# Attention scores of two units issued together behind the weighing, and a copy on VectorE one unit sooner

## The diff under test

`score_pair` issues both units of a pair one behind the other, after `weigh(t - 2)`, with one wait for the older exponentials. `unit` gives the two units of a pair different pairs of heads (so they lie in four row tiles), and different key blocks: the even unit never needs a correction, the odd one always does. `weigh` waits once for both units of its pair, and takes each head's keys and values block from its own unit. VectorE's `take_out` comes at unit 2 of a group instead of unit 3, so in front of that pair's correction and not behind it. The side steps "logits", "back" and "values" of TensorE are cut in two halves, in two successive steps.

```diff
             i = u // 2 % KB
-            return u // (4 * KB) % G4, u // (2 * KB) % QC, i // 2 + i % 2 * (KB // 2), u % 2
+            i, qc, diagonal = u // 2 % KB, u // (2 * KB) % QC, u % 2
+            return u // (4 * KB) % G4, qc, i // 2 + (qc if diagonal else 1 - qc) * (KB // 2), (i + u) % 2
...
-                        eng.wait_ge(s["fixed"], fixes(u))
+                        eng.wait_ge(s["fixed"], u // 2 + 1)
...
-                    if u % (2 * KB) == 3 and n > 0:
+                    if u % (2 * KB) == 2 and n > 0:
                         take_out(n - 1)
...
-                if u % (UNITS // G4) == 0:
-                    pe.wait_ge(s[f"stack{g}_loaded"], stacks_in(g, b))
                 before = min(max(128 * kb - CH * qc, 0), CH)
-                if u >= 3:
-                    pe.wait_ge(s["exped"], u - 2)
...
+            def score_pair(t):
+
+                if 2 * t % (UNITS // G4) == 0:
+                    g, b = unit(2 * t)[0], 2 * t // UNITS
+                    pe.wait_ge(s[f"stack{g}_loaded"], stacks_in(g, b))
+                if t >= 1:
+                    pe.wait_ge(s["exped"], 2 * t - 1)
+                scores(2 * t)
+                scores(2 * t + 1)
...
             def weigh(t):
 
                 n, i = t // KB, t % KB
-                g, _, kb, _ = unit(2 * t)
                 b = 2 * t // UNITS
                 if i == 0 and n >= 1:
                     pe.wait_ge(s["ot_copied"], n)
+                pe.wait_ge(s["exped"], 2 * t + 2)
                 for j in range(HG):
-                    u = 2 * t + j // 2
-                    pe.wait_ge(s["exped"], u + 1)
+                    u = 2 * t + (j // 2 + t) % 2
+                    g, _, kb, _ = unit(u)
...
                 for t in range(first, end):
-                    if EARLY_UNITS // 2 <= t < steps:
-                        scores(2 * t)
                     if t >= 2:
                         weigh(t - 2)
                     if EARLY_UNITS // 2 <= t < steps:
-                        scores(2 * t + 1)
+                        score_pair(t)
...
     "pe": {1: ("logits", 3), 3: ("z", 2), 5: ("weights", 2), 7: ("scores", 3), 9: ("back", 2),
...
+    "pe": {0: ("logits", 3, 0), 1: ("logits", 3, 1), 3: ("z", 2, None), 5: ("weights", 2, None), 7: ("scores", 3, None),
+           9: ("back", 2, 0), 10: ("back", 2, 1), 13: ("a_t1", 2, None), 15: ("z", 3, None), 17: ("weights", 3, None),
```

More of the change, by code:

```diff
@@ L131 @@
 FIRST = {
[L132 to L136, removed]
+    "pe": {0: ("logits", 3, 0), 1: ("logits", 3, 1), 3: ("z", 2, None), 5: ("weights", 2, None), 7: ("scores", 3, None),
+           9: ("back", 2, 0), 10: ("back", 2, 1), 13: ("a_t1", 2, None), 15: ("z", 3, None), 17: ("weights", 3, None),
+           21: ("a_t2", 2, None), 22: ("back", 3, 0), 23: ("back", 3, 1), 25: ("queries", 2, None),
+           29: ("a_t1", 3, None), 31: ("keys", 2, None), 32: ("values", 2, 0), 33: ("values", 2, 1), 37: ("a_t2", 3, None),
+           39: ("q_norms", 2, None), 41: ("k_norms", 2, None), 45: ("queries", 3, None), 47: ("keys", 3, None),
+           48: ("values", 3, 0), 49: ("values", 3, 1), 53: ("q_norms", 3, None), 55: ("k_norms", 3, None),
+           57: ("bound", 1, None), 61: ("spread", 1, None)},
     "dve": {4: ("pick", 3), 5: ("drop", 3), 8: ("z_copy", 2), 10: ("total", 3), 12: ("share", 3), 13: ("zs", 2),
@@ L153 @@
 EARLY = {
[L154 to L157, removed]
+    "pe": {69: ("heads", 0, None), 71: ("heads", 1, None), 73: ("out", 0, None), 77: ("out", 1, None), 79: ("t1", 0, None),
+           85: ("t2", 0, None), 87: ("t1", 1, None), 93: ("logits", 0, 0), 94: ("logits", 0, 1), 95: ("t2", 1, None),
+           97: ("logits", 1, 0), 98: ("logits", 1, 1), 101: ("scores", 0, None), 103: ("z", 0, None),
+           105: ("weights", 0, None), 109: ("scores", 1, None), 111: ("z", 1, None), 112: ("back", 0, 0), 113: ("back", 0, 1),
+           117: ("weights", 1, None), 119: ("turn", 0, None), 120: ("back", 1, 0), 121: ("back", 1, 1),
+           125: ("turn", 1, None)},
     "dve": {141: ("heads_hi", 0), 142: ("heads_lo", 0), 144: ("heads_hi", 1), 145: ("heads_lo", 1), 148: ("attn_add", 0),
@@ L502, in build @@
         turn_after = {KB * (n + 1) + 3: ("turned", n) for n in range(NB * G4 * QC - 1)}
-        early_uses = [use for _, use in sorted([(t, (name, c)) for t, (name, c) in FIRST["pe"].items()] +
-                                               [(t, (name + "_end", c)) for t, (name, c) in EARLY["pe"].items()] +
+        early_uses = [use for _, use in sorted([(t, (name, c)) for t, (name, c, part) in FIRST["pe"].items() if part != 1] +
+                                               [(t, (name + "_end", c)) for t, (name, c, part) in EARLY["pe"].items() if part != 1] +
                                                list(turn_after.items()))]
@@ L588, in unit @@
         def unit(u):
-            i = u // 2 % KB
-            return u // (4 * KB) % G4, u // (2 * KB) % QC, i // 2 + i % 2 * (KB // 2), u % 2
-        def fixes(u):
-            g, qc, kb, hp = unit(u)
-            return 2 * (CH // 128) * (u // (2 * KB)) + 2 * (kb % (CH // 128)) + hp + 1
+            i, qc, diagonal = u // 2 % KB, u // (2 * KB) % QC, u % 2
+            return u // (4 * KB) % G4, qc, i // 2 + (qc if diagonal else 1 - qc) * (KB // 2), (i + u) % 2
         EARLY_UNITS = 2
@@ L1725, in attention @@
                 take_bound(0)
-                for u in range(EARLY_UNITS):
-                    fix_scores(u)
+                fix_scores(EARLY_UNITS - 1)
                 attn_units(0, 2 * BRANCH_AT)
@@ L1786, in split_matmul, with tiles_of @@
                 return pe.matmul(out, w_hi, v_lo, start=False, stop=stop)
+            def tiles_of(part):
+                return range(TPC) if part is None else range(TPC // 2 * part, TPC // 2 * (part + 1))
             def take_in(c):
@@ L1829, in norm_out, with router_logits @@
                 last.then_inc(s["t2_ready"], 1)
-            def router_logits(r, n, c):
+            def router_logits(r, n, c, part=None):
                 kr = route_at(r, c)
                 weights = r_split[:, 0 if r < 2 else 1].rearrange("p i e -> p (i e)")
[L1834 to L1837, removed]
+                if part != 1:
+                    pe.wait_ge(s["xn_ready"], nth_hi(n, c))
+                    pe.wait_ge(s["small_ready"], 1)
+                    if kr >= 1:
+                        pe.wait_ge(s["logit_step"], kr)
                 if r < 2 or (r == 2 and c < len(BASE["last"])):
                     side_free("logits", kr)
-                for t in range(TPC):
+                for t in tiles_of(part):
                     at = slice(c * CH + 128 * t, c * CH + 128 * (t + 1))
@@ L1844, in router_logits @@
                     last = pe.matmul(out, xn_lo[:, at], weights, start=False, stop=True)
-                last.then_inc(s["logits_ready"], 1)
+                if part != 0:
+                    last.then_inc(s["logits_ready"], 1)
             def router_scores(r, c):
@@ L1967, in lora_front, with lora_back @@
                 lora_weights(r, c)
-            def lora_back(r, c):
+            def lora_back(r, c, part=None):
                 k = (r - 2) * NC + c
                 at = chunk(c)
[L1973 to L1981, removed]
+                if part != 1:
+                    if c >= 1:
+                        pe.wait_ge(s["x_lora" if r == 2 else "x_done"], c)
+                    if r == 2 and c < QC:
+                        side_free("back", c)
+                    split_matmul(bank[:, stage_bank(OUT1, r, c), :], sq_hi[:, 1, :], sq_lo[:, 1, :], xn_hi[:, at], xn_lo[:, at],
+                                 True, False)
+                if part != 0:
+                    pe.wait_ge(s["zs_lo_ready"], k + 1)
+                    split_matmul(bank[:, stage_bank(OUT1, r, c), :], sq_hi[:, 3, :], sq_lo[:, 3, :], *parts_of(r, c),
+                                 False, True).then_inc(s["out1_ready"], 1)
             def routed_norm(n, r, version):
@@ L2003, in keys, with values_in @@
                              True, True).then_inc(s["k_ready"], 1)
-            def values_in(c):
-                pe.wait_ge(s["xn_ready"], nth_hi(LN_ATTN, c))
-                for t in range(TPC):
+            def values_in(c, part=None):
+                if part != 1:
+                    pe.wait_ge(s["xn_ready"], nth_hi(LN_ATTN, c))
+                for t in tiles_of(part):
                     at, out = slice(c * CH + 128 * t, c * CH + 128 * (t + 1)), bank[:, V_BANK[c], 128 * t:128 * (t + 1)]
                     last = split_matmul(out, xn_hi[:, at], xn_lo[:, at], sq_hi[:, WV, :], sq_lo[:, WV, :], True, True)
-                last.then_inc(s["v_ready"], 1)
+                if part != 0:
+                    last.then_inc(s["v_ready"], 1)
             def norms(c):
@@ L2111, in attn_steps @@
                     if t in FIRST["pe"]:
-                        name, c = FIRST["pe"][t]
-                        early_free(name, c)
```

(33 more changed lines are left out.)

## The computation

```python
qh, kh, vh = (heads(q), heads(k_rec), heads(v_rec))     # 16 heads of 8
scores = jnp.einsum('bhqd,bhkd->bhqk', qh, kh) * scale
decay = jnp.exp(-LAMBDA_DECAY * TIME_STEP * jnp.abs(idx[:, None] - idx[None, :]))
scores = scores * decay[None, None, :, :]
attn = jax.nn.softmax(scores, axis=-1)
out = jnp.einsum('bhqk,bhkd->bhqd', attn, vh)
...
x = x + 0.5 * _L1_ffn_ref(_layernorm(x, axis=-1), ...)
x = x + _L1_attn_ref(_layernorm(x, axis=-1), ...)
x = x + 0.5 * _L1_ffn_ref(_layernorm(x, axis=-1), ...)
```

## The kernel as it stood

| what | value |
|---|---|
| median of 3 runs | 743.59 us (741.96 to 746.9) |
| profiled execution | 740.13 us |
| its span | 738.3 us |
| TensorE matmuls busy | 657.8 us (89%) |
| ScalarE busy | 543.0 us (74%) |
| VectorE busy | 491.6 us (67%) |
| exponentials (L1054), 256 | 262.2 us busy, 13.6 us idle ahead of them |
| weighing matmuls (L2087) | 70.3 and 68.2 us |
| chain that ended last | TensorE 45%, of it L2087 15% and L2065 11% of the span; ScalarE 9% |

### One profiled run, no edit

How to read it: one execution, slowest core, us unless ns; L and a number is a source line. 1 busy time by engine, 2 the same in 40 slices (tenths; PEclk the granted TensorE clock), 3 DMA queues, 4 the chain that set the end, 5 groups by cost and what they waited for, 6 DMA issues and landing times.

```text
span 738.3 us, 11173 instructions
## 1 busy us (share of the span) xinstructions
PE 657.8 (89%) x3623; PEld 382.4 (52%) x3623; DVE 491.6 (67%) x1275; ACT 543.0 (74%) x745; POOL 287.3 (39%) x309
## 2 busy tenths in 40 slices
PE   3898999989998999999986599999999999999847
PEld 2576666667676777676755223343433333333334
DVE  4888988879899899898983334456542444544344
ACT  4766576668767777576572589999999999999722
POOL 3377466776757765554644310122310000000010
PEclk9999999999999999999997579999999999999966
DMA  9100333223322333232312995000059800000000
GB/s 233 57 1 32 114 106 96 91 83 100 98 101 93 100 100 97 86 101 95 98 39 72 189 196 164 1 1 1 1 105 192 162 1 1 1 1 15 15 3 29
DMA packets 31950, 56.64 MB, mean 77 GB/s; under 512 B 4704, under 2 KB 13376, under 8 KB 30384
## 3 DMA queue, kind: packets, MB, share of 16 engines
q1 hardware_dynamic: 30704, 55.48, 28.4%
q0 software_dynamic: 224, 0.34, 0.2%
q10 hardware_dynamic: 960, 0.07, 0.1%
HBM read 35.72 MB, written 3.38 MB: 53 GB/s over the span
## 4 chain that ended last, share of the span: by engine, by line
PE 45%; DVE 15%; issue 14%; POOL 13%; ACT 9%; DMA 1%; SPq 1%; ACTq 1%; DVEq 0%; POOLq 0%
PE bank L2087 15%; PE bank L2065 11%; POOL act_parts L782 8%; PE bank L1784 4%; ACT raw_w L1054 3%; PE bank L1786 3%; PE bank L1785 3%; DVE act L1338 3%; DVE bank L1327 2%; DVE up L1316 2%; POOL rstd L729 2%; DVE stats L1176 2%; PE bank L1932 1%; SPq L641 1%; PE bank L2095 1%
## 5 line engine op out<-in xcount | busy, mean ns | idle before, releaser
L1054 ACT ACTIVATE raw_w<-bank,minus_c 128x1024 f32<-128x1024 f32 x256 | 262.2, 1127 | 13.6 <-PE bank L2087 12.7
L782 POOL TENSOR_TENSOR act_parts<-act,act_parts 128x512 fp32r<-128x512 f32 x128 | 167.8, 1314 | 104.2 <-ACT act_parts L980 102.5
L980 ACT ACTIVATE act_parts<-act 128x512 fp32r<-128x512 f32 x128 | 80.7, 631 | 97.2 <-DVE act L1338 97.0
L1627 DVE TENSOR_TENSOR bank<-bank,fix 128x256 f32<-128x256 f32 x128 | 55.2, 432 | 140.5 <-PE bank L2065 140.4
L1784 PE MATMUL bank<-xn_parts,w_hi 128*128 128x512 f32 x256 | 109.0, 426 | 13.8 <-DVE up L1316 9.8
L1316 DVE TENSOR_SCALAR up<-bank,b_up 128x512 f32<-128x512 f32 x128 | 95.1, 743 | 24.2 <-PE bank L1786 22.1
L1786 PE MATMUL bank<-xn_parts,w_hi 128*128 128x512 f32 x256 | 101.2, 395 | 0.0
L1785 PE MATMUL bank<-xn_parts,w_lo 128*128 128x512 f32 x256 | 100.7, 393 | 0.0
L1338 DVE SCALAR_TENSOR_TENSOR act<-up,bank 128x512 f32<-128x512 f32 x128 | 86.5, 676 | 0.0
L726 POOL TENSOR_SCALAR var_eps<-mean_var 128x4 f32<-128x4 f32 x28 | 6.4, 228 | 199.6 <-DVE mean_var L1180 172.4
L966 ACT ACTIVATE bank<-bank,b_gate 128x512 f32<-128x512 f32 x112 | 73.1, 652 | 10.4 <-PE bank L1786 10.2
(11 more groups left out here) (242 smaller groups left out, 1053.8 us busy)
## 6 DMA issues: line engine op xcount, KB each, us to landing
grow<-scores SPq DMA_DIRECT2D x68, 256.0 KB, 3.2
early<-scores SPq DMA_DIRECT2D x44, 256.0 KB, 3.2
raw_w<-in_gate_up SPq DMA_DIRECT2D x4, 512.0 KB, 10.4
w_lo<-gelu_parts SPq DMA_DIRECT2D x8, 256.0 KB, 5.4
w_lo<-act_parts SPq DMA_DIRECT2D x8, 256.0 KB, 5.5
w_hi<-gelu_parts SPq DMA_DIRECT2D x6, 256.0 KB, 4.7
w_hi<-act_parts SPq DMA_DIRECT2D x6, 256.0 KB, 5.6
x_tok<-in_x SPq DMA_DIRECT2D x4, 256.0 KB, 4.3
```

Source lines behind the costliest of these rows:

```text
L782: pool.tensor_tensor(act_lo[:, j % NACT, :], act[:, j % NACT, :], act_hi[:, j % NACT, :].bitcast(F32), ALU.subtract).then_inc(s["lo_ready" ...
L980: eng.activation(act_hi[:, j % NACT, :], act[:, j % NACT, :], ACT.Copy).then_inc(s["hi_ready"], 1)
L1054: eng.activation(probs[:, u % NP, :], pair, ACT.Exp, bias=minus_c[:, b:b + 1])\
```

## Timing with the edit

Change in run time: -1.0%.

The changed kernel takes 735.32 us (median of 20 runs, 732.89 to 737.71), the kernel before 742.65 us (20 runs, 737.01 to 746.9): a ratio of 0.9899, 95% interval 0.988 to 0.9917, so 7.3 us less.

A forecast was written before the change was run, and what follows sets the result against it. The prediction took ScalarE's exponential in attention as the bound, TensorE the near second. Of 12.7 us idle put down to TensorE, 4 stay and about 8 go, giving 735.5 us, range 729 to 748.

The forecast's parts named there:

- The bound: In attention, ScalarE's exponential over 1,024 scores per partition: 254 need about 266 us between 419.9 and 695.4 us.
- near second: TensorE in attention, 39.71 of 40 us busy beside ScalarE's 38.24.
- Scores of a pair from 0.85 to an estimated 0.5 us: TensorE's two units of scores, heads in different row tiles and no wait between: together 0.5 us instead of 0.85.
- 12.7 us of idle time, 4 of them stay: ScalarE's idle time in attention put down to TensorE, 12.7 us in 24 waits; 4 expected to stay.
- 1.05 us an exponential: ScalarE's pace in attention, exponentials back to back: 8.38 / 8 = 1.05 us each.
- the forecast 8 us: ScalarE's idle time in attention expected to go: about 8 of the 12.7 us put down to TensorE.
- The copy: VectorE's copy in attention moves off the corrected unit, which has another 1.05 us; no separate gain given.
- The way to the other side: Weighing and side step before a whole pair idle ScalarE 0.4 us more at some 50 places: about 760 us; slower 0.17.

## Review

### Why the prediction was right in its time, and where its sum was wrong

**The main cause.** The gain comes from issuing two units of scores in four row tiles, joined to a choice of key blocks that makes the first unit of every pair free of a correction. With both the kernel took 735.32 us, 0.9899 of the 742.65 us before. Without that choice the changed kernel took 755.1 us (1.0185 of the kernel before), and the order alone, put into the kernel before, 750.26 us (1.0114). The price of the order is the correction: with a corrected first unit, scores (0.44 us), correction (0.43 us) and hand-overs do not fit behind the one exponential that still runs, and 12.9 of ScalarE's 21.3 us of idle time waited for VectorE with the order alone, 15.1 of 26.4 without the choice of key blocks. TensorE's granted clock fell again in the middle of the stage in both, so part of their loss may be the clock's. With TensorE's old order put back the changed kernel took 775.07 us (1.0459), at mean clocks of 0.925 to 0.933; but there the new choice of heads puts neighbours into the same row tiles, so this run shows that the two parts belong together, not what the key blocks are worth with the old order and the old heads.

A higher clock is not the whole of the gain. On one chip, six runs of the changed kernel with its side steps whole took 732.16 to 735.73 us at mean clocks of 0.953 to 0.96, and 21 runs of the kernel before took no less than 737.08, at 0.951 to 0.965.

**The bound, right only as a near tie.** The prediction called ScalarE's exponential the bound and TensorE a near second. In the profile's chain of work that ended last, weighing and scores have 15% and 11% of the span before and the exponentials 3%; after, 7%, 3% and 14%. So in the kernel before TensorE set the pace more than the prediction allowed, and ScalarE does after the change. From 500 to 540 us, at a granted clock of 1.00, TensorE lost 5 us of busy time and ScalarE got no busier (38.24 and 38.09 us); but a wait of TensorE at a halved side step lies there, and with the side steps whole ScalarE was busy 39.19 us.

**Scores of a pair from 0.85 to an estimated 0.5 us, right where a step stood between.** The trace shows 0.44 us, and over the stage 115.4 us of scores became 67.4. The Trainium skill, TensorEngine Tiling (Array Packing), section Key Properties, states that different tiles can work in parallel; this trace agrees, by that 0.44 us for two units beside 0.42 for one. The prediction overlooked that the kernel before did this already where the second unit of a pair and the first of the next had no step between them: both took 0.50 us from 436.59 to 437.09, at a granted clock of 1.00.

**"12.7 us of idle time, 4 of them stay", mis-sized.** The prediction took 12.7 us of ScalarE's idle time, put down to TensorE, as nearly all that could be won. 9.8 us of such waits stayed, not 4. 5.9 of them are four stops of 1.84, 1.32, 1.33 and 1.42 us behind halved side steps: the first half stands a step earlier than the whole one did, and TensorE waits there 1.89, 1.15, 1.16 and 1.16 us for VectorE. With the steps whole these four stops are 0.57, 0.38, 0.38 and 0.58 us. The halved steps were part of the sum, and they bring nothing that can be measured: with them whole the kernel took 733.36 us (0.9918 of the kernel before, 0.9899 with them halved). The pace was off too: the prediction set 1.05 us an exponential, and 57 in a row take 57.45 us, 1.01 each. At that pace 256 need 258 us of the 278.6 that they took before, so some 20 us were there to be won.

**What the sum left out.** It counted no half clock. A pair at a granted clock of 0.50 cost TensorE 3.26 us before where a step stood between two units, 2.65 where none did, and 2.55 after, against ScalarE's 2.02: there TensorE is the bound, and a pair is worth 0.7 or 0.1 us. The Trainium skill, TensorE: Matmul & The Clock Gate, Part 1, names two levels of the array's clock, 1.2 and 2.4 GHz; this trace agrees, with weighings of 1.90 us at 0.50 and 1.05 us at 1.00. In the two profiles the first 48 exponentials gained 5.7 us, of which about 2.9 show up in the means of seven profiles.

It also took a stop to cost its idle time alone. The 57 exponentials that pass in 57.45 us are recorded with 1.10 us or more each, so each starts about 0.1 us before the record ahead of it ends, and a stop loses that as well. The other 208 exponentials, all at clock 1.00, gained 2.4 us: the listed stops fell from 18 to 9 but their idle time only from 7.3 to 6.6 us, and the rest is about 0.1 us for each stop that went, and shorter stops that are not listed.

So the forecast 8 us met the measured 7.3 us by another sum: fewer of the listed waits went, and the half-clock start made it up. That the two came out alike is luck. How the 7.3 us of the medians divide between the start, later falls of the clock and the rest was not settled.

**The copy, right in direction.** The prediction moved VectorE's copy of a group's sums off the corrected unit. With the copy back behind the correction, the changed kernel took 737.16 us, ratio 0.9948 beside 0.9899: about half of the gain. But the same move in the kernel before cost 0.8% (746.89 us); the copy paid only together with the rest of the change.

**The way to the other side, not met.** It said that weighing and side step in front of a whole pair would idle ScalarE 0.4 us at some 50 places. The profile after has 12 waits for the scores, 9.8 us together: of the 2.02 us of two exponentials, scores and weighing of a pair leave 2.02 - 0.44 - 0.99 = 0.59 us (the weighing from 604.76 to 605.75) for a step, which four transposes of 0.58 us just fit into.

### What to carry to other kernels

When two halves of a matrix engine's work are put side by side, see which of their results the next engine needs first, and put the one without further steps there: here that choice turned a loss of 1.9% into a gain of 1.0%. Work out the pace of a near-second engine at both levels of its clock; a stage that another engine bounds at 1.00 can be bound by it at 0.50. Undo the parts of a change one at a time: here the order loses without the choice of key blocks and wins with it, and the halved steps bring nothing. Before a step is moved earlier, see when its input is ready: the first halves made TensorE wait for VectorE.

### What the runs showed that was not expected

TensorE's granted clock fell to 0.50 in the middle of the stage, and stayed there while its matmuls filled the time: with the old order and the new choice of heads TensorE is busy 4.00 of 4.00 us at 0.50 from 504 to 508 us, and again from 508 to 512 us. Ahead of that fall it had a gap of 1.12 us and small matmuls of 128 columns around 500 us. In the kernel before it took 16.4 us from the first exponential (417.87 to about 434.3) to rise, with TensorE busy 14.97 of 16.00 us; in the kernel after 5.5 us; but with the side steps whole it took about 10 us, and in the kernel before with the sooner copy about 9. Thirteen extra matmuls in the changed kernel raised it ahead of the stage (1.00 from 416 to 420 us), and from 424 to 428 us it was at 0.50 again. The runs' times follow it: of the changed kernel with the extra matmuls, the run with a mean clock of 0.965 took 733.98 us and the one at 0.943 took 743.66 us.
